# Mamba-2 layer with a ternary MLP: row sums placed right behind z, decay rows sent ahead of the y stores, three pieces of VectorE and GpSimd work moved

## The edit

- `cumulate` makes the rows of both chunks with one matmul of 32 output partitions in the place of two of 16, and it stands ahead of `intra(u, 1, 0)` in TensorE's step, right behind the last z projection. `acs_row` becomes 32 x 2 x 128.
- In VectorE's step `statistics` moves into the time of chunk 0, `normalise` takes its old place, and `finish(u, 0)` and `cum_copy` now stand ahead of `mask(u, 1, 1)`.
- SyncE sends the decay rows of unit n ahead of the store of y of chunk 0.
- GpSimd does `ln_root` at the head of its step, and x.D begins behind `keep_history` of unit n for chunk 0, and behind the last mask of unit u for chunk 1.

```diff
--- before.py
+++ after.py
@@ -169,7 +169,7 @@
         tri = sb("tri", [P, P])
         ones = sb("ones", [P, P])
 
-        acs_row = sb("acs_row", [HEADS, 2, TOK])
+        acs_row = sb("acs_row", [CH * HEADS, 2, P])
         st = sb("st", [P, 2, CH, 6])
         mv = sb("mv", [P, 2, CH, 2])
         rstd = sb("rstd", [P, 2, CH])
@@ -314,8 +314,7 @@
                     wait(sp, row_ready, u, 1)
                     for c in range(CH):
                         wait(sp, bc_loaded[c], u.back(2), 16)
-                    sp.dma_start(acs_d[u.b].rearrange("c h i -> h c i"),
-                                 acs_row[:, u.b, :].rearrange("h (c i) -> h c i", c=CH)
+                    sp.dma_start(acs_d[u.b].rearrange("c h i -> (c h) i"), acs_row[:, u.b, :]
                                  ).then_inc(row_stored.sem, 16)
                     wait(sp, row_stored, u, 16)
                     for c in range(CH):
@@ -327,8 +326,8 @@
                 def step(u):
                     load(u.ahead(2))
                     store_z(u)
+                    spread_rows(u.ahead(1))
                     store(u, 0)
-                    spread_rows(u.ahead(1))
                     store(u, 1)
 
                 def load_weights(part, c0, c1):
@@ -368,12 +367,15 @@
                                      power_t[:, :], u, rstd_eps, rstd_ready)
 
                 def step(u):
+                    n = u.ahead(1)
+                    ln_root(u.ahead(2))
                     for c in range(CH):
-                        if c == 1:
-                            ln_root(u.ahead(2))
                         if c == 0:
                             wait(pool, x_tok_ready, u, PAIRS)
-
+                            if n.exists():
+                                wait(pool, hist_done, n, 2)
+                        else:
+                            wait(pool, s_ready, u, CH * G2)
                         wait(pool, y_ready, u, c)
                         pool.tensor_tensor(
                             xd[:, :].rearrange("p (h d) -> p h d", d=HD),
@@ -445,10 +447,8 @@
                     a_u = a[:, u.b, :, :].rearrange("p c h -> p (c h)")
                     pe.matmul(bank[:, 0:CH * HEADS], tri[:, :], a_u, start=True, stop=True)
                     pe.matmul(bank[:, 32:32 + CH * HEADS], ones[:, :], a_u, start=True, stop=True)
-                    for c in range(CH):
-                        ins = pe.matmul(bank[0:HEADS, (c + 1) * P:(c + 2) * P], a[:, u.b, c, :], tri[:, :],
-                                        start=True, stop=True)
-                    ins.then_inc(cum_ps.sem, 1)
+                    pe.matmul(bank[0:CH * HEADS, P:2 * P], a_u, tri[:, :], start=True, stop=True
+                              ).then_inc(cum_ps.sem, 1)
 
                 def project_z(u, i):
                     x_free(u, ("z", i))
@@ -589,10 +589,10 @@
                     off_diagonal(u, 1, 0)
                     off_diagonal(u, 1, 1)
                     next_z(3)
+                    if more:
+                        cumulate(n)
                     intra(u, 1, 0)
                     intra(u, 1, 1)
-                    if more:
-                        cumulate(n)
                     transpose_xn(n.ahead(1), 0)
                     new_state(u, 1, 0)
                     new_state(u, 1, 1)
@@ -846,7 +846,7 @@
                     bank = x_bank(u, ("cum", 0))
                     acs = bank[:, 0:CH * HEADS].rearrange("p (c h) -> p c h", c=CH)
                     tot = bank[:, 32:32 + CH * HEADS].rearrange("p (c h) -> p c h", c=CH)
-                    accT = bank[0:HEADS, P:P + TOK]
+                    accT = bank[0:CH * HEADS, P:2 * P]
                     wait(dve, cum_ps, u, 1)
                     dve.tensor_copy(acs_row[:, b, :], accT).then_inc(row_ready.sem, 1)
                     dve.tensor_copy(cum[:, b, 0], acs).then_inc(cum_step.sem, 1)
@@ -968,6 +968,7 @@
                     next_conv(3)
                     add_state(u, 0, 0)
                     if more:
+                        statistics(n.ahead(1))
                         dt_bias(n)
                     next_conv(4)
                     if more:
@@ -978,20 +979,18 @@
                     scale_inputs(u, 1)
                     if more:
                         dt_first(n)
-                    if more:
-                        statistics(n.ahead(1))
+                        normalise(n.ahead(1))
                     mask(u, 1, 0)
                     if more:
                         dt_second(n)
                     from_state(u, 1, 0)
                     from_state(u, 1, 1)
-                    if more:
-                        normalise(n.ahead(1))
+                    finish(u, 0)
+                    if more:
+                        cum_copy(n)
                     mask(u, 1, 1)
-                    finish(u, 0)
                     add_intra(u, 1, 0)
                     if more:
-                        cum_copy(n)
                         xn_low(n.ahead(1), 0)
                     decay_state(u, 1)
                     add_state(u, 1, 0)
```

## The program it belongs to

```python
# u: (2, 4096, 512), all float32; 16 heads of 64, state 128, chunk 128
zxbcdt = layernorm(u) @ in_proj_w.T                 # z 1024 | xBC 1280 | dt 16
xBC = silu(conv_b + sum(conv_w[:, k] * xp[:, k:k + L, :] for k in range(4)))
dt = softplus(dt_raw + dt_bias); a = dt * -exp(A_log)
A_cs = cumsum(a, axis=chunk)
Lmat = exp(A_cs[i] - A_cs[j]) for j <= i, else 0
y = einsum(C.B[i, j] * Lmat * dt[j], x)             # inside a chunk
y = y + (C . state_before_chunk) * exp(A_cs)        # from the chunks before
y = y + x * D
y = rmsnorm(y * silu(z)) * norm_w @ out_proj_w.T;  x1 = u + y
out = x1 + bitlinear(relu(bitlinear(ln(x1)) + low_rank)**2)
```

## Where the time went without the edit

| what | value |
|---|---|
| median of 3 runs | 3092.77 us (3091.84 to 3092.87) |
| the profiled execution's own time | 3085.11 us |
| its span in the trace | 3083.3 us |
| granted TensorE clock, mean | 0.983 |
| busy over the span: PE, PEld, DVE, ACT, POOL | 2956.6, 2506.2, 2222.9, 1722.4, 236.4 us |
| busy in 400 to 1400 us (first phase): PE, DVE, ACT, POOL | 964.22, 908.84, 789.43, 117.67 us |
| busy in 1500 to 3000 us (second phase): PE, DVE, ACT, POOL | 1465.46, 854.60, 541.94, 58.88 us |

### Profiler output for the unedited kernel

The page is one execution under the profiler, slowest core; times in us unless marked ns, Lnnn a source line. Parts: engine busy times, 40 slices in busy tenths (PEclk is TensorE's granted clock), DMA queues, the critical chain, the costliest instruction groups (busy, mean ns, idle before and its releaser), DMA issues. The chain is left out here.

```text
span 3083.3 us, 57153 instructions
## 1 busy us (share of the span) xinstructions
PE 2956.6 (96%) x20956; PEld 2506.2 (81%) x20956; DVE 2222.9 (72%) x4141; ACT 1722.4 (56%) x3518; POOL 236.4 (8%) x260
## 2 busy tenths in 40 slices
PE   8999999999999999999669999999999999999999
PEld 7777777778777877877358898888988988988988
DVE  6899889899988988988675555555555555555554
ACT  5787787778778777787632332432433433423423
POOL 0111101111110111111000000000000000000000
PEclk8999999999999999999779999999999999999999
DMA  3223313322321331232421121221221221221210
GB/s 126 86 101 123 115 70 123 123 80 105 123 114 71 123 123 70 115 123 86 177 96 56 68 82 46 76 82 44 78 82 44 78 80 46 78 72 51 82 54 15
DMA packets 82280, 268.71 MB, mean 87 GB/s; under 512 B 10624, under 2 KB 12032, under 8 KB 73488
## 3 DMA queue, kind: packets, MB, share of 16 engines
q1 hardware_dynamic: 82208, 267.85, 23.3%
HBM read 183.42 MB, written 84.41 MB: 87 GB/s over the span
## 5 line engine op out<-in xcount | busy, mean ns | idle before, releaser
L1444 PE MATMUL q<-x2T_hi,fc 128*128 128x256 f32 x2048 | 518.6, 287 | 0.6 <-ACT r L1518 0.6
L1445 PE MATMUL q<-x2T_lo,fc 128*128 128x256 f32 x2048 | 507.2, 281 | 0.0
L1456 PE MATMUL q<-proj,r_hi 128*128 128x512 f32 x1024 | 407.3, 398 | 0.0
L1456 PE MATMUL q<-proj,r_lo 128*128 128x512 f32 x1024 | 404.9, 395 | 0.0
L869 DVE SCALAR_TENSOR_TENSOR acc<-raw,cw,acc 128x256 f32<-128x256 f32 x960 | 392.3, 473 | 4.6 <-ACT acc L669 3.7
L115 PE MATMUL ps_x<-xnT_hi,w_hi 128*128 128x256 f32 x1280 | 387.2, 302 | 1.5 <-DVE xnT_lo L813 1.5
L1444 PEld LDWEIGHTS q<-x2T_hi,fc 128*128 128x128 f32 x2048 | 387.5, 189 | 0.9 <-ACT r L1518 0.8
L1445 PEld LDWEIGHTS q<-x2T_lo,fc 128*128 128x128 f32 x2048 | 387.9, 189 | 0.0
L707 ACT ACTIVATE e_buf<-e_buf,cum 128x128 f32<-128x128 f32 x1024 | 325.4, 393 | 71.7 <-DMA e_buf<-acs_dram 71.7
L115 PE MATMUL ps_x<-xnT_lo,w_hi 128*128 128x256 f32 x1280 | 359.9, 281 | 0.0
L115 PE MATMUL ps_x<-xnT_hi,w_lo 128*128 128x256 f32 x1280 | 359.8, 281 | 0.0
(11 more groups left out here) (188 smaller groups left out, 6416.4 us busy)
## 6 DMA issues: line engine op xcount, KB each, us to landing
e_buf<-acs_dram SPq DMA_DIRECT2D x64, 1024.0 KB, 5.8
gate_in_dram<-zs SPq DMA_DIRECT2D x32, 1024.0 KB, 8.1
gated_dram<-y SPq DMA_DIRECT2D x64, 512.0 KB, 3.0
y_in<-gated_dram SPq DMA_DIRECT2D x32, 1024.0 KB, 6.0
z_in<-gate_in_dram SPq DMA_DIRECT2D x32, 1024.0 KB, 7.8
x_in<-x_dram SPq DMA_DIRECT2D x32, 512.0 KB, 6.1
x<-x_dram SPq DMA_DIRECT2D x32, 512.0 KB, 3.6
out_dram<-o_buf SPq DMA_DIRECT2D x64, 256.0 KB, 2.0
```

The source lines that it names most:

```text
L1444: pe.matmul(dst, w, xnT_hi[:, k, :], start=(k == 0), stop=False)
L1445: pe.matmul(dst, w, xnT_lo[:, k, :], start=False, stop=False)
L1456: ins = pe.matmul(ps_d[c][:, :], t[:, f, c * P:(c + 1) * P], proj[:, f, :], start=(f == 0 and t is r_hi), stop=(f == MF - 1 and t is r_lo))
```

## Measured

Change in run time: -1.5%.

The changed kernel takes 3043.82 us (median of 4 runs, 3043.08 to 3045.14) against 3092.31 us for the kernel before in the same comparison (4 runs, 3087.68 to 3092.87): 48.5 us less, a ratio of 0.9847 with a 95% interval of 0.983 to 0.9864. The profiled executions differ by 40.8 us in span, 3083.3 against 3042.5 us.

A forecast was written before the change was run, and what follows sets the result against it. The prediction took TensorE to bound the first phase, where the whole change acts. 1.63 + 0.2 - 0.5, about 1.3 us a unit, gave 40 us over 31 steps: 3053 us, range 3036 to 3074.

The forecast's parts named there:

- TensorE's waits for add_intra and for xn_low: First phase, near the end of chunk 1: two TensorE waits for VectorE, 1.63 us a unit, most of which should go.
- the sooner xn_low: Row copies moved into VectorE's idle 2.89 us: xn_low ends about 1.8 us earlier, against TensorE's 0.65 us wait.
- The stretch that was summed: TensorE's unit in the first phase: 1.63 us of waits + 0.2 - 0.5, about 1.3 us a unit gained.
- The term against it: Second half's xn_low comes behind decay_state, which x.D on GpSimd may hold up: new short waits, some 0.5 us.
- The row matmul: On TensorE, one row matmul less saves about half of 0.61 us, less what is pipelined: some 0.2 us.
- That decay rows and x.D of chunk 0 give nothing: Sooner decay rows and shorter xdt beside x.D (2.95 us) get no gain, since no TensorE wait hangs on either.
- The strongest way to a slower kernel: x.D blocks VectorE's SBUF work ahead of the second xn_low; waits grow about 0.6 us a unit, 3111 us; slower 0.05.

## Review

### Why the prediction was right, and where its sum was not

The prediction, 40 us less with a range of 3036 to 3074 us, held: the kernel went from 3092.3 to 3043.8 us.

**The main cause of the measured gain is the place of one addition.** finish(u, 0), the 1.2 us addition of x.D (x times D, made on GpSimd) to the finished chunk, stood on VectorE between the last mask and add_intra, for which TensorE waited in every unit; the change moves it into the time in which VectorE waits for ScalarE's exponentials. With this addition alone moved in the kernel before (and x.D of chunk 1 begun behind the mask, so that it does not start ahead of it) the kernel took 3046.35 us against 3089.28 us, and with it alone put back in the changed kernel 3078.69 us against 3043.82.

**The way in which that addition cost time is not the predicted one alone.** The prediction took TensorE's waits for add_intra and for xn_low (the low part of the next input), 1.63 us a unit, as the loss, and TensorE did wait so. But the next unit's first x product needs the second xn_low; this stands on VectorE behind decay_state, the scaling of the running state, and decay_state ended 1.08 us behind x.D wherever x.D had begun ahead of it. x.D of chunk 1 in turn overwrites what finish reads and cannot start before finish is done. The traces show it in the distances from the end of the last mask (medians of the 22 or 23 units from 400 to 1400 us) beside the length of the unit, all in us:

| kernel | to the start of x.D | to the next unit's first x product | unit |
|---|---|---|---|
| before | 1.21 | 5.72 | 44.86 |
| before, with the row copies alone moved | 1.21 | 5.69 | 44.87 |
| changed, with finish alone put back | 1.21 | 5.69 | 44.85 |
| before, with finish alone moved | 0.16 | 4.67 | 43.77 |
| changed | 0.16 | 4.67 | 43.80 |
| changed, with x.D behind decay_state | 2.49 | 3.86 | 42.98 |

The steps of 1.05 and 0.81 us are the unit's 1.06 and 0.82 us. No run separates what finish cost by way of add_intra from what it cost by way of x.D.

**The step that failed is that the moved row copies leave a gain through the sooner xn_low** (0.65 us, less the 0.5 us of new waits). With the row copies and their matmuls alone moved the kernel took 3081.42 us and the unit stayed at 44.87 us, though the wait for xn_low had gone; with finish alone moved that wait stayed at 0.51 us and the unit was as short as with the whole change. What the copies save ahead of the transposes comes back as waits behind decay_state, which cannot end before x.D has. With the copies alone moved, 0.64 us went from the one place and 0.60 us came in the other.

**The stretch that was summed came out near the sum.** From the last z product of a unit to the first x product of the next the median is 10.63 us before and 9.58 after. From the first x transposes to the third intra product it took 1.97 and 1.25 us, and from there to the input's transposes 1.33 and 0.69 us: 1.36 us less, of the 1.63 us that the prediction counted as the waits to be closed.

**The term against it, 0.5 us for waits behind decay_state, held in kind and was too small.** x.D on GpSimd holds decay_state up (2.02 us for 1.22), so c_dot_b, the product of C and B for the next unit, starts 0.54 us behind the last x transpose instead of 0.22, and the first x product 0.68 us behind c_dot_b instead of 0.28: 0.72 us in all. That this comes from x.D was shown by starting x.D of chunk 1 only behind decay_state: decay_state took 1.21 us, both waits went, and the kernel took 3018.44 us. The Trainium skill, page "SBUF — State Buffer", section "SBUF: two separate sides", says that a GpSimd operation that reads SBUF and a VectorE operation with two SBUF inputs take a shared pair of ports exclusively, whoever starts first. By that rule decay_state should run only once x.D has ended; the trace agrees, x.D ends at 846.49 + 1.90 = 848.39 us and decay_state 1.07 us later, while VectorE's PSUM reads beside x.D keep their 0.68 us.

**The row matmul** was sized rightly as work, 0.61 to 0.41 us, but brings no visible time: with the new order and still two row matmuls the unit was 43.76 us. The stretch from the last z product to the state products fell from 3.00 to 2.60 us, half of it by the move of these matmuls alone (2.80 us with two of them moved). TensorE spends what it saves there on the wait for the last mask: from the first x transposes to the third intra product it took 0.97 us with finish alone moved and 1.25 us with the whole change.

**That decay rows and x.D of chunk 0 give nothing** held. With finish alone moved, ScalarE still waited 2.1 us a unit for its decay rows and xdt, which runs beside x.D of chunk 0, still took 2.07 us on average, at the same length of unit. But these parts are not harmless by themselves: with finish, the copies and the matmuls put back and all else of the change kept, the kernel took 3117.13 us, 25 us more than before; TensorE's wait for add_intra grew from 0.98 to 1.78 us a unit, because the last mask itself came later (VectorE waited 3.8 us for the exponentials ahead of it, and 2.9 before). Why it did was not tested.

**The clock was left out, and that the traces differ by just the predicted 40 us is partly luck.** Four units of the trace of before ran some 3 us at 1.2 GHz right behind the two waits, 1.45 us longer each, 5.8 us in all; the changed kernel has no such unit in the first phase. With 1.06 us a unit over 31 steps, 32.9 us, this makes 38.7 of the 40.8 us by which the two traces differ. The medians differ by 48.5 us, since the profiled execution of before, 3085.11 us, was shorter than the 3087.68 to 3092.87 us of the compared runs. In 18 further runs of the kernel before the mean granted clock was 0.980 to 0.982, against 0.983 in the profiled one, which points to more such units in them; no trace shows them.

**The strongest way to a slower kernel**, x.D blocking VectorE's SBUF work for its whole length, was a real cost but a smaller one: it lengthened decay_state by 0.8 us and not by the 1.90 us of x.D, and cost 25 us of the gain instead of the whole.

### What to carry to other kernels

When the engine that bounds a stage waits for another, look at what that other engine does between its own last wait and the operation waited for: work that depends on neither belongs into the wait ahead. Moving one such addition gave nearly all the gain here (42.9 of 48.5 us, at the same length of unit); the parts around it added nothing that could be seen, and without it they cost 25 us. Before counting two waits of one engine as two gains, ask whether the second is set by a chain that stays: follow it back from the operation that opens the next unit, here over VectorE to GpSimd, and see which operation starts it.

### What the runs showed of the hardware

TensorE's clock fell to half behind two waits as short as 1.25 and 0.65 us in one unit, with 0.69 us of the 2 us before it busy, though such waits passed without it in most units. In the kernel with the row copies alone moved it fell once, behind a single wait of 2.02 us. In the kernel with finish alone put back one wait of about 1.3 us stood in every unit, and the clock kept 1.00 from 100 to 1400 us. The dips are thus worth looking for behind waits of this size, and what else decides whether one comes, the runs do not show.

The layer norm's small addition on GpSimd, 128 x 2 elements, took 1.00 us beside a mask before and 2.71 us beside the six convolution operations of VectorE after the change; its second step began as these ended, at 831.74 us. Nothing waited for it here. The Trainium skill's page "Perfetto Trace Analysis", section "GPSIMD Engine Instruction", warns that a GpSimd span in a profile is not to be trusted, so this is read from the start of the next operation.
